# One step of a bf16 split in the narrow attention: the high-part subtraction on GpSimd and the middle-part cast on ScalarE, in place of VectorE

## The edit

For every batch but the first, GpSimd subtracts the high parts in pair 1, as soon as ScalarE has cast them, and ScalarE casts the middle parts after pair 2's slot 1, once a new semaphore says that the subtraction is done. VectorE does neither any more; for the first batch it still does both. The rest, and the order of what GpSimd does afterwards, is unchanged.

```diff
                     elif step in (1, 2) and once and j:
+                        pass
                     elif step == 1:
                         dve.wait_ge(s.hi_ready, j + 1)
                         do.free(dve.tensor_tensor(qk, qk, slot(j, HI), ALU.subtract))
...
+                def take_high_off(j):
+                    pool.wait_ge(s.hi_ready, j + 1)
+                    do(pool.tensor_tensor(qk, qk, slot(j, HI), ALU.subtract))
+                    pool.engine_nop().then_inc(s.rest_made, 1)
...
                         if once and r == 1 and j:
                             add_out_bias(j - 1)
+                        if once and r == 1:
+                            take_high_off(j + 1)
...
+                def split_middle(j):
+                    act.wait_ge(s.rest_made, j)
+                    act.activation(slot(j, MID), qk, ACT.Copy).then_inc(s.mid_ready, 1)
...
                         if once and j + 1 < B and at == SPLIT_AT[0]:
                             split_high(j + 1)
+                        if once and j + 1 < B and at == (2, 1):
+                            split_middle(j + 1)
```

More of the change, by code:

```diff
@@ L2033, in narrow_attention @@
                        "probs_ready pv_done sums_ready sumsT_psum out_ready first_ready inverse_ready normal_ready rest_ready "
-                       "aoT_psum aoT_ready proj_psum x_added")
+                       "aoT_psum aoT_ready proj_psum x_added rest_made")
         sa = [pb(f"a{i}", [P, 512]) for i in range(NA)]
@@ L2326, in split @@
                         dve.tensor_copy(slot(j, HI), qk).then_inc(s.hi_ready, 1)
+                    elif step in (1, 2) and once and j:
+                        pass
                     elif step == 1:
```

## The computation

```python
q, k = _rope(split_heads(x @ Wq + bq)), _rope(split_heads(x @ Wk + bk))
v = split_heads(x @ Wv + bv)
scores = jnp.einsum('bhqd,bhkd->bhqk', q, k) / np.sqrt(D_K)
probs = jax.nn.softmax(scores, axis=-1)
attn = jnp.einsum('bhqk,bhkd->bhqd', probs, v)
return attn.transpose(0, 2, 1, 3).reshape(B, S, D_MODEL) @ Wo + bo
```

## Baseline

| what | before |
|---|---|
| median of three runs | 2647.92 us |
| profiled execution | 2653.97 us, span 2652.2 us |
| TensorE busy over the span | 2196.8 us (83%) |
| VectorE busy | 1958.0 us (74%) |
| ScalarE busy | 1788.1 us (67%) |
| GpSimd busy | 988.2 us (37%) |

### Its profile

How to read it: one execution, slowest core, us unless ns; L and a number is a source line. 1 busy time by engine, 2 the same in 40 slices (tenths; PEclk the granted TensorE clock), 3 DMA queues, 4 the chain that set the end, 5 groups by cost and what they waited for, 6 DMA issues and landing times. The chain is left out here.

```text
span 2652.2 us, 47713 instructions
## 1 busy us (share of the span) xinstructions
PE 2196.8 (83%) x15155; PEld 1125.9 (42%) x15155; DVE 1958.0 (74%) x5765; ACT 1788.1 (67%) x4541; POOL 988.2 (37%) x1512
## 2 busy tenths in 40 slices
PE   3768785748888888589999999997868888888888
PEld 2446463512222225434444444445334444444453
DVE  4547626759989967768777777776688888888766
ACT  2224223327777774568888878785479999999965
POOL 2643354345445413600000000005645555555437
PEclk8889586759999996799999999999979999999999
DMA  4420514022322310100000000000020111111001
GB/s 140 112 84 13 155 40 135 1 48 59 78 53 55 79 25 1 33 1 1 2 1 1 2 1 2 2 2 1 7 64 1 33 33 33 33 33 33 1 1 32
DMA packets 227640, 94.85 MB, mean 36 GB/s; under 512 B 175746, under 2 KB 215490, under 8 KB 227394
## 3 DMA queue, kind: packets, MB, share of 16 engines
q1 hardware_dynamic: 220864, 83.46, 12.6%
q0 software_dynamic: 3584, 7.58, 1.0%
q10 hardware_dynamic: 2946, 0.77, 0.2%
HBM read 30.66 MB, written 19.17 MB: 19 GB/s over the span
## 5 line engine op out<-in xcount | busy, mean ns | idle before, releaser
L2345 DVE TENSOR_REDUCE s_neg_max<-s_ps_a 128x1 f32<-128x512 f32 x1024 | 662.3, 684 | 141.7 <-PE s_ps_a L2151 129.2
L2613 ACT ACTIVATE s_pT<-s_ps_t 128x512 f32<-128x512 f32 x1024 | 646.1, 659 | 135.8 <-PE s_ps_t L2185 116.4
L2604 ACT ACTIVATE s_first<-s_ps_a,s_neg_max 128x512 f32<-128x512 f32 x512 | 412.0, 805 | 14.0 <-DVE s_neg_max L2345 13.7
L2531 POOL TENSOR_SCALAR s_first<-s_first,s_rec 128x512 f32<-128x512 f32 x384 | 301.6, 801 | 282.6 <-DVE s_rec L2351 282.5
L2197 PE MATMUL s_ps_t<-ident,s_first 128*128 128x128 f32 x2048 | 313.6, 284 | 64.2 <-ACT s_pT L2613 51.2
L2977 DVE CUSTOM_DVE_ANT_0 s_e<-s_ps_a,w_alibi 128x128 f32<-128x128 f32 (+3 forms) x512 | 225.9, 488 | 126.7 <-PE s_ps_a L2813 126.3
L2151 PE MATMUL s_ps_a<-s_lanesT 64*128 64x512 bf16 x1024 | 272.2, 398 | 36.8 <-DMA s_lanesT<-n_lanes 21.2
L2197 PEld LDWEIGHTS s_ps_t<-ident,s_first 128*128 128x128 f32 x2048 | 220.5, 141 | 160.9 <-ACT s_pT L2613 117.4
L2215 PE MATMUL s_ps_o<-s_pT,n_v_pad 128*32 128x512 f32 x2048 | 272.8, 606 | 12.2 <-ACT s_oT L2619 12.2
L3085 ACT ACTIVATE s_e<-s_e,s_neg_max 128x128 f32<-128x128 f32 (+3 forms) x512 | 282.1, 564 | 0.0
L3093 ACT ACTIVATE s_pT<-s_ps_t 128x384 f32<-128x384 f32 (+1 forms) x320 | 156.3, 532 | 115.5 <-PE s_ps_t L2840 88.8
(11 more groups left out here) (428 smaller groups left out, 4138.4 us busy)
## 6 DMA issues: line engine op xcount, KB each, us to landing
s_y_rows<-s_zeros SPq DMA_DIRECT2D x4, 2048.0 KB, 10.0
s_parts<-s_y_rows SPq DMA_DIRECT2D x32, 256.0 KB, 3.8
s_token_rows<-s_rows SPq DMA_DIRECT2D x2, 2176.0 KB, 10.3
s_Wi<-L_ffn_experts_inter SPq DMA_DIRECT2D x2, 1792.0 KB
x<-L_attn_x SPq DMA_DIRECT2D x4, 512.0 KB, 8.1
out<-x SPq DMA_DIRECT2D x8, 256.0 KB, 2.3
s_lanesT<-n_lanes SPq DMA_TRANSPOSE x64, 4.6
s_shiftedT<-n_lanes SPq DMA_TRANSPOSE x64, 2.4
```

Source lines behind the costliest of these rows:

```text
L2345: dve.tensor_reduce(neg_max[:, column(n):column(n) + 1], sa[n % NA][:], AX.X, ALU.max, negate=True).then_inc(s.max_ready, 1)
L2531: do.free(pool.tensor_scalar(f, f, rec1[:, n:n + 1], 1.0, ALU.mult, ALU.mult))
L2604: act.activation(first[:, g % NF, n % PU, :], sa[n % NA][:], ACT.Exp, bias=neg_max[:, n:n + 1], accum_out=sum1[:, n % (NR * PU):n % (NR * ...
L2613: act.activation(pT[:, n % NP, :], st[n % NK][:], ACT.Exp).then_inc(s.probs_ready, 1)
```

## Measured

Run time went down by 0.56%.

The changed kernel takes 2629.97 us, the median of 20 runs (2613.02 to 2639.85), against 2643.43 us for the kernel before, also over 20 runs (2624.47 to 2663.37). The ratio is 0.9944, with a 95% interval of 0.9925 to 0.9963: faster by 0.56%, about 13.5 us of the medians.

A forecast was written before the change was run, and what follows sets the result against it. VectorE was taken as the nearest limit, closely coupled with TensorE and ScalarE. Of 13.5 us taken off VectorE, half, 6.5 us, was counted as real, giving 2641.5 us, range 2634 to 2649.

The forecast's parts named there:

- a term of the sum: At the split in each batch: about 1.6 us go to ScalarE, mostly hidden; half of VectorE's saving counted, 6.5 us.
- the limiter: In the main stretch of the attention: VectorE is the nearest limit, 351 of 400 us, but not a lone one.
- the whole saving: VectorE's 1.22 us subtraction and 0.71 us cast in each of seven batches: 13.5 us in all, 0.51%.
- the three banks: Three PSUM banks each way couple the engines; with ScalarE's former idle time they hide most of its 1.6 us per batch.
- ScalarE was to reach the middle cast some 0.5 us before the subtraction was done and wait: At the middle cast: with VectorE faster, ScalarE arrives some 0.5 us before GpSimd's estimated 2.4 us subtraction ends.
- ScalarE's 1.05 us was to cost part of the saving: ScalarE's middle cast, forecast at 1.09 us like the high one, within about 1.6 us per batch, mostly hidden.
- The halving: Over seven batches: half of VectorE's saving counted as real, 7 x 0.95 = 6.5 us, 0.25% of the time.
- GpSimd and the transposes: GpSimd's 2.4 us subtraction fits inside its 2.89 us idle time; copies behind it and transposes hardly move.
- The rival, slower through a late GpSimd: ScalarE stands 1.5 us or more before the middle cast, TensorE lacks banks: 2653.5 us; slower by over 0.5%: chance 0.05.

The follow-up runs named there:

- the run with the overlaps: Changed kernel with a spare subtraction and cast put back on VectorE in their old places, GpSimd's subtraction kept; layer 412.5 us against 387.2.

## Looking back

### Why the prediction missed: the saving came back almost whole

**The cause.** VectorE's 1.93 us a batch (a subtraction of 1.22 us and a cast of 0.71) stood in a stretch in which VectorE never waited, so the layer got nearly all of it back. The layer took 399.7 us from its first to its last by-key product before the change and 387.2 after it. With a subtraction and a cast of the same lengths put back on VectorE in the same places, on data that nobody uses, and GpSimd's subtraction left out, it took 399.6 us again. So the rest of the change, ScalarE's cast in place of VectorE's and the new order, gains nothing by itself.

**The step that failed** is a term of the sum. The prediction named the limiter rightly (VectorE, with the maxima that TensorE waits for) and put the whole saving at 13.5 us, but counted half of it, 6.5 us, as real. It charged about 1.6 us a batch to ScalarE, for a wait and a longer cast there, and though it expected ScalarE's idle time and the three banks to hide most of this, it still took off half. Measured were 12.5 us, 1.79 us a batch. Two parts of the term were wrong:

- *ScalarE was to reach the middle cast some 0.5 us before the subtraction was done and wait.* It waited in none of the seven batches. GpSimd's subtraction took 2.14 us and not the estimated 2.4, and ScalarE did not come earlier: the exponential ahead of the cast began at 632.07 us, 2.64 us after the VectorE maximum that the comparison starts from (629.43), and at 650.90 before, 2.65 us after that maximum (648.25). VectorE's lead had not reached ScalarE at that slot; the subtraction was done at 631.96.
- *ScalarE's 1.05 us was to cost part of the saving.* With the cast left out the layer took 386.4 us, so it costs 0.8 us in all, 0.11 a batch. Before the change ScalarE had idled for TensorE at that place, 1.25 us ahead of one exponential; behind a VectorE that is no longer late ScalarE spent that time on the cast and had no wait again until 0.45 us at 638.18. These 0.8 us are most of what is missing of the full saving: 399.7 - 386.4 = 13.3 of 13.5 us.

**What the rows could have told.** The halving had no row behind it. Row by row, VectorE worked without a gap from one wait for TensorE (0.66 us, at 648.25) to the next (0.34 us, at 657.27), and both operations stood between them. What was taken out of that stretch moved its end forward by as much, less what the next wait took: that wait grew by 0.13 us, and with ScalarE's cast left out it was 0.34 us again. The layer's averages, 351 us for VectorE against 339 for TensorE, do not say where either waits. (Two slips in the sums changed nothing: 7 x 0.95 is 6.65, not 6.5, and 648.57 + 2.4, the end forecast for the subtraction, is 650.97, not 651.1.)

**The place, not the engine.** The same 1.9 us of VectorE's time put into pairs 6 and 7 of the batch, where VectorE waits for TensorE, cost 1.7 us in all, 0.24 us a batch and not 1.79: the layer took 388.9 us. So VectorE limits one part of each batch, and TensorE another, in a layer where their busy times differ by little.

**GpSimd and the transposes** were forecast rightly in their effect, not in every wait. The subtraction mostly fits into GpSimd's idle time, but the next shift began about 0.7 us later than its maxima allowed (632.13 us, with the maxima there at 631.32). The copies behind it began 3.89 us after the first maximum of the comparison, and 4.62 before: earlier, though by less than VectorE's gain. Over the whole trace TensorE waited 44.0 us for transposed lanes, and 43.7 before, and with ScalarE's cast left out the layer was 13.3 of the 13.5 us shorter with GpSimd's subtraction in place: it cost next to nothing.

**The rival, slower through a late GpSimd,** did not come about: the subtraction was done 0.6 us before ScalarE's cast began.

**The chances.** The full saving was put at 0.51%, so that a gain of over 0.5% got 0.13. The layer's own gain, 12.5 us, is 0.47% of 2643.43 us; the runs say 0.56% with an interval from 0.37% to 0.75%, which cannot tell the two sides of 0.5% apart. The predicted 2641.5 us also started from a median of three runs, 2647.92 us, and the median over 20 is 4.5 us lower; that part of the miss is chance. The forecast of the difference, 6.4 us, is what failed: the medians moved by 13.5 us and the layer by 12.5.

### What to carry to other kernels

When a few operations are to leave an engine, read its timeline from its last wait before them to its first wait behind them. Where it never idled in between, here, nearly their full time came back, up to what the next wait took up; where it waited right behind them, their time cost little, however busy the engine was on average. Look in the same way at the engine that receives the work: time in which it idled only for the one that was late was almost free here. And where operations of two engines on on-chip tiles would overlap, see first whether one stands still.

### What the hardware showed that was not expected

VectorE's subtraction of two tiles in on-chip memory took 2.41 us when GpSimd's subtraction had begun 0.81 us before it, and 1.22 us when GpSimd was not at work; GpSimd's took 2.14 us either way. VectorE stood still until GpSimd was done: its subtraction ended 1.08 us after GpSimd's both with 1.33 us of overlap and with 0.30. With six such overlaps and a short one the layer took 412.5 us, and 399.6 without them. The two subtractions also read one tile in common, the high parts, and no run here tells that from a shared path to the memory. Operations without a common tile stalled too, and the other way round: GpSimd's cast of 8 elements a partition took 0.56 us and not 0.22 when it began inside VectorE's spare cast, and ended 0.08 us after it.

```profile
649.79 0.71 DVE L2332 CAST s_spare_lanes<-s_spare_qk 128x1024 bf16<-128x1024 f32 x1
...
650.02 0.56 POOL L2535 CAST n_lanes<-s_sr 128x8 bf16<-128x8 f32 x1
```

VectorE's row maxima, which read PSUM, were not slowed beside GpSimd's subtraction: three in a row took 1.89 us there (from 629.43 us in the changed kernel, 1.50 us of it beside the subtraction) and 1.89 us where GpSimd was idle:

```profile
653.52 1.89 DVE L2348 TENSOR_REDUCE s_neg_max<-s_ps_a 128x1 f32<-128x512 f32 x3 [1.04 <-PE s_ps_a L2151]
```

That is why the change could put GpSimd's subtraction next to VectorE's maxima at no cost to them. The Trainium skill's page "SBUF — State Buffer", section "Who interferes with whom", says that a VectorE instruction with two SBUF inputs contends with a GpSimd instruction that reads SBUF, that the shared pair of ports is an exclusive lock for which the order of issue decides who waits, and that `tensor_reduce` does not contend on this chip; this case's traces agree, with 2.41 us against 1.22 and 1.89 against 1.89. The page "Perfetto Trace Analysis" of the Trainium skill, section "Optimizing Scalar/DVE Operations", warns that moving work between VectorE and GpSimd might not help because of that port; here it did, by 9.3 us for the subtraction (399.7 us before, 390.4 with the cast still on VectorE), and VectorE's maxima beside it kept their length.

Of the 25.3 us by which the run with the overlaps was longer than the changed kernel, VectorE's added time is 20.8 us. The rest goes with TensorE's clock: behind four of the seven splits the granted clock fell from full to 0.50 (1.2 GHz) for some 3 us, after TensorE had waited for the late maxima, and those batches took 53.85 to 54.27 us, against 52.70 for one at full clock. In the other runs the granted clock was 1.00 from 40 us after the layer's first by-key product to near its end. Why one batch, in which TensorE had been nearly as idle (1.45 us of work in 4 us, against 1.47 where the clock fell), kept its clock is open.
